# Attention with a FFN of experts: x laid out turned by the host, the normalisation behind the query product, the end of attention in another order

## The chip, the cores and the metric

One core of a Trainium2 chip runs the kernel. The metric is device microseconds of one execution. The kernel before took 1476.31 us, the median of three runs (1475.89 to 1478.78).

## The reference

x has 8 batches of 512 rows of 512 numbers, in float32. Two blocks are added to it, each on a layer norm of what it gets: cross attention to ctx (16 query heads of 32, two key and value heads, rotary positions, a mask on keys), and a FFN of 8 experts, of which each row uses two, with a shared one beside them.

```python
x = x + xattn(layernorm(x), ctx, ctx, mask, wq, wk, wv, wo)
x = x + ffn(layernorm(x), Wr, Wg, Wu, Wd, Sg, Su, Sd, expert_bias)

# layernorm: (x - mean) / sqrt(var + 1e-5), over the last axis
# xattn:     Q = rope(split(query @ wq)); K = rope(split(key @ wk)); V = split(value @ wv)
#            softmax(where(mask == 0, -1e9, Q @ K^T / sqrt(32))) @ V, heads joined, @ wo
# ffn:       two largest of x @ Wr + bias, softmax of the two as weights of
#            (silu(x @ Wg[e]) * (x @ Wu[e])) @ Wd[e]; plus (silu(x @ Sg) * (x @ Su)) @ Sd
```

## The kernel before, in words

The work is tiled by 128 rows: a batch has four tiles of x and four of ctx. Attention runs as a row of bodies, each with the same five programs side by side, one per engine: `start` prepares batch 0 (its q, k and v), `first`, six `middle` and `last` each do the attention of one batch, and `end` finishes the last one. In a batch a loop runs over 64 steps u, which are 16 heads by 4 tiles of queries: TensorE makes scores (L716), VectorE adds the bias and takes the row minimum (L875), ScalarE the exponential (L537), TensorE turns the probabilities (`four`, L628 to 631), and ScalarE or VectorE take them out of PSUM. What else there is to do is hung on these steps by tables, one per engine (`PE_AT`, `DVE_AT`, `ACT_AT`, `SP_AT`, `POOL_AT`): at step u the engine does the entries listed there, in their order. So the order on each engine is written out, and only semaphores hold an engine back. The entries of a batch prepare the *next* batch (kinds `xT`, `q`, `kv`, `kT`, `qT`), and weight, scale and project finished groups of four heads (`out`, `inverse`, `spread`, `att`, `wo`).

A tile of x goes this way in the kernel before. SyncE loads it (`load_x`, L317 to 319). VectorE takes its statistics and moments (`stats_of`, `moments_of`, L812 to 823), GpSimd the inverse deviation by a power of -0.5 (`inverse_root`, L426), VectorE normalises in place (`normalise`, L828), TensorE turns it by four transposes (`turn_x`, entries `xT`) into one of a ring of four PSUM banks, ScalarE rounds it to the type of a fast product (`xT_hi`, L512), VectorE takes what the rounding left (`x_low`: `xT_lo` is the PSUM bank less `xT_hi`, L832), and TensorE multiplies by wq in three products, high by high, low by high, high by low (L671 to 673). VectorE rotates the result (`rotate`, L843 to 846) and GpSimd adds its two parts (L448). There is one `moments` and one `rstd` for all tiles, so a tile's moments wait until the tile before is normalised. Tables: `DVE_AT` has `stats`, `moments`, `xn`, `x_low`, `q`; `PE_AT` has `xT`, `q`.

Beside that, weights of the experts are split into a high and a low half in pieces: SyncE loads a piece (L357), GpSimd splits it (L468, L470), SyncE saves the halves (L362). SyncE also copies the turned queries into stacks (L349) for the scores, in the same queue.

The FFN's programs are generators (`following`), and `next(following)` runs one stretch of them inside the last attention body: loads of the shared weights and constants on SyncE, splits of these weights on GpSimd (L1184, L1188), and in `end` the load of the rows of x that attention has written (`b_x_in`, L1067), their statistics (L1566) and normalisation (L1575). In `end` TensorE turns the last group's inverse sums (L661), multiplies probabilities by values (`weighted`, L735), spreads the inverse over the heads (`spread_inverse`, L667), and VectorE scales (`att`, L898) before the product with wo.

In `start` the weights wq come in 512-column pieces into `probs` (not yet needed), ScalarE rounds them (L577) and VectorE takes the low half (`wq_lo`, L944).

## Time and profile before

| | |
|---|---|
| median of three runs | 1476.31 us |
| profiled execution | 1480.61 us, of which the span of the trace is 1478.8 |
| TensorE busy | 1399.5 us, 95% of the span |
| TensorE's weight loads (beside its products) | 1087.1 us, 74% |
| VectorE busy | 964.2 us, 65% |
| ScalarE busy | 865.6 us, 59% |
| GpSimd busy | 547.8 us, 37% |

The shares are means over stages that differ. `start` lasts to about 58 us, the first batch to 143, the six middle ones to 703, the last to 785 and `end` to 818; then the FFN alone. TensorE (PE) is the fullest engine in the whole, and VectorE (DVE) and ScalarE (ACT) are nearly as full in the middle batches. GpSimd is POOL in the rows, SyncE SP, and SPq is the queue in which SyncE issues DMAs. A row's bracket says how long the engine stood idle ahead of the instruction, and what ended that.

### The profile page before, as it was taken

The numbers are of one execution on the slowest core, as the hardware profiler recorded it, in microseconds if no ns is written. First come the engines' busy times: TensorE is split into PE (matmuls) and PEld (weight loads), VectorE is DVE, ScalarE is ACT, GpSimd is POOL, SyncE is SP. The second block draws the span as 40 slices with busy tenths as digits, with TensorE's granted clock in tenths as the row PEclk, the third lists the DMA queues.
The fourth block names the chain that finished last, engine by engine and source line by source line (L and its number), as shares of the span: only waits on it lengthen the run. The fifth ranks groups of instructions, "written<-read, shape, count | busy, mean of one in ns | idle before, by whom it ended". The sixth has DMA issues, their size and how long they took to land.

```text
span 1478.8 us, 28504 instructions
## 1 busy us (share of the span) xinstructions
PE 1399.5 (95%) x8234; PEld 1087.1 (74%) x8234; DVE 964.2 (65%) x2660; ACT 865.6 (59%) x1994; POOL 547.8 (37%) x670
## 2 busy tenths in 40 slices
PE   5698999999999999999897899999999999999997
PEld 4576777777776777778564677787777888888885
DVE  4687979888798797988765666666653334334332
ACT  1489888888888888888983222222212334344342
POOL 2342332423324233242234342222223555555552
PEclk9799999999999999999998999999999999999999
DMA  5334445464454644544465232222236788886552
GB/s 167 95 110 139 121 139 166 113 178 122 141 152 112 177 130 138 159 118 142 116 183 167 97 86 86 83 84 85 87 122 189 185 200 217 222 193 114 105 85 37
DMA packets 141462, 198.25 MB, mean 134 GB/s; under 512 B 34943, under 2 KB 72575, under 8 KB 141314
## 3 DMA queue, kind: packets, MB, share of 16 engines
q1 hardware_dynamic: 119954, 158.33, 35.2%
q0 software_dynamic: 17952, 33.64, 12.5%
q10 hardware_dynamic: 3408, 4.46, 0.9%
q8 instruction: 74, 1.21, 0.4%
q14 instruction: 74, 0.61, 0.1%
HBM read 97.10 MB, written 69.35 MB: 113 GB/s over the span
## 4 chain that ended last, share of the span: by engine, by line
PE 73%; DVE 6%; ACT 5%; issue 4%; DMA 4%; SPq 4%; POOL 4%; another core or an unknown queue 0%; POOLq 0%; DVEq 0%; ACTq 0%
PE psum L1388 12%; PE psum L1390 12%; PE psum L1389 12%; PE psum L630 10%; PE psum L716 5%; PE psum L735 5%; PE psum L671 3%; PE psum L672 3%; PE psum L673 3%; SPq L349 3%; ACT a_probs L537 2%; PE psum L1455 2%; DVE a_probs L875 2%; ACT a_probsT L543 1%; DMA w_halves<-a_w_lo 1%
## 5 line engine op out<-in xcount | busy, mean ns | idle before, releaser
L537 ACT ACTIVATE a_probs<-a_probs,a_low 128x512 f32<-128x512 f32 x512 | 367.6, 718 | 95.5 <-DVE a_low L875 93.5
L875 DVE CUSTOM_DVE_ANT_0 a_probs<-psum,a_bias 128x512 f32<-128x512 f32 x512 | 347.7, 686 | 74.0 <-PE psum L716 71.5
L630 PE MATMUL psum<-a_ident,a_probs 128*128 128x128 f32 x2048 | 311.5, 275 | 12.7 <-ACT a_probsT L543 6.4
L630 PEld LDWEIGHTS psum<-a_ident,a_probs 128*128 128x128 f32 x2048 | 245.2, 141 | 83.2 <-ACT a_probs L537 33.6
L716 PE MATMUL psum<-a_kT,a_q_stack 128*128 128x512 f32 x512 | 248.0, 486 | 10.1 <-issue 5.6
L543 ACT ACTIVATE a_probsT<-psum 128x512 f32<-128x512 f32 x376 | 218.6, 582 | 4.4 <-PE psum L630 3.6
L1257 POOL DMA_INDIRECT out<-b_y,b_pairs_sb x71 | 113.2, 1594 | 149.8 <-DMA out<-b_y,b_pairs_sb 81.1
L468 POOL CAST a_w_hi<-a_w_raw 128x256 fp32r<-128x256 f32 x96 | 38.2, 398 | 303.2 <-DMA w_halves<-a_w_lo 157.8
L1693 DVE SCALAR_TENSOR_TENSOR b_v_hidden<-b_v_hidden,psum 128x256 f32<-128x256 f32 x71 | 29.9, 421 | 165.6 <-ACT b_v_hidden L1353 83.9
L735 PE MATMUL psum<-a_probsT,a_v 128*32 128x512 f32 x1024 | 118.1, 602 | 0.5 <-ACT a_probsT L543 0.5
L1388 PE MATMUL psum<-b_w,b_vT_hi 128*128 x284 | 117.3, 413 | 0.0
L881 DVE COPY a_probsT<-psum 128x512 f32<-128x512 f32 x136 | 93.3, 686 | 29.2 <-PE psum L630 28.6
L1390 PE MATMUL psum<-b_w,b_vT_lo 128*128 x284 | 111.5, 393 | 0.0
L716 PEld LDWEIGHTS psum<-a_kT,a_q_stack 128*128 128x128 f32 x512 | 98.3, 192 | 17.0 <-issue 9.8
L1389 PE MATMUL psum<-b_w,b_vT_hi 128*128 x284 | 110.7, 390 | 0.0
L1353 ACT ACTIVATE b_v_hidden<-psum 128x256 f32<-128x256 f32 x71 | 27.2, 383 | 131.0 <-PE psum L1390 129.2
L537 ACT ACTIVATION_READ_ACCUMULATOR a_probs<-a_probs,a_low 128x1 f32 x512 | 97.5, 190 | 0.0
L1241 POOL DMA_INDIRECT b_rows<-xn_rows,b_pairs_sb x71 | 73.7, 1038 | 33.9 <-issue 30.6
L1178 POOL DMA_INDIRECT pairs<-b_pair,b_slot x64 | 68.9, 1076 | 35.3 <-DVE b_token L1648 18.7
L735 PEld LDWEIGHTS psum<-a_probsT,a_v 128*32 128x32 f32 x1024 | 30.2, 110 | 67.1 <-issue 65.6
L1168 POOL TENSOR_TENSOR b_rstd<-b_moments,a_half 128x1 f32<-128x1 f32 x32 | 19.4, 606 | 157.5 <-DVE b_moments L1568 157.0
L1297 ACT ACTIVATE b_act_half<-psum 128x512 f32<-128x512 f32 x32 | 19.1, 597 | 96.3 <-PE psum L1390 94.1
(203 smaller groups left out, 3099.6 us busy)
## 6 DMA issues: line engine op xcount, KB each, us to landing
b_w<-w_halves SPq DMA_DIRECT2D x16, 1536.0 KB
a_q_stack<-a_qT_hi SPq DMA_DIRECT2D x256, 64.0 KB, 2.0
a_q_stack<-a_qT_lo SPq DMA_DIRECT2D x256, 64.0 KB, 2.0
w_halves<-a_w_hi SPq DMA_DIRECT2D x96, 128.0 KB, 2.0
w_halves<-a_w_lo SPq DMA_DIRECT2D x96, 128.0 KB, 1.9
a_x_in<-in_x SPq DMA_DIRECT2D x32, 256.0 KB, 3.0
a_ctx_in<-in_ctx SPq DMA_DIRECT2D x32, 256.0 KB, 3.3
a_x_res<-in_x SPq DMA_DIRECT2D x32, 256.0 KB, 3.0
```

What stands on the lines that cost most here:

```text
L537: nc.scalar.activation(probs[:, h % 2, t], probs[:, h % 2, t], ACT.Exp, bias=low[:, h % H, t:t + 1], scale=-1.0, accum_out=total[:, h // G ...
L543: nc.scalar.activation(probsT[:, ring(h, t)], psum[:, t_bank(h, t)], ACT.Copy).then_inc(s["t_freed_act"], 1)
L630: last = nc.tensor.transpose(out[:, P * i:P * (i + 1)], src(i), identity[:])
L716: nc.tensor.matmul(psum[:, t % 2], q_stack[:, stack_slot(h), P * t:P * (t + 1)], kT[:, batch, at // REP], start=True, stop=True).then_inc( ...
L735: last = nc.tensor.matmul(psum[DK * j:DK * (j + 1), OUT, P * t:P * (t + tiles)], v[:, batch, c, DK * (h // REP):DK * (h // REP + 1)], turn ...
L875: nc.vector.tensor_tensor_reduce(probs[:, h % 2, t], psum[:, t % 2], bias[:, t], 1.0, HUGE, ALU.add, ALU.min, low[:, h % H, t:t + 1]).then ...
L881: nc.vector.tensor_copy(probsT[:, ring(h, t)], psum[:, t_bank(h, t)]).then_inc(s["t_freed_vec"], 1)
L1241: pool.indirect_dma_start(out=rows[:, n % X_SLOTS], out_offset=None, in_=xn_all, in_offset=bass.IndirectOffsetOnAxis(ap=pairs_sb[:, n, 0:1 ...
L1257: pool.indirect_dma_start(out=out_all, out_offset=bass.IndirectOffsetOnAxis(ap=pairs_sb[:, n, 0:1], axis=0), in_=y[:, n % Y_SLOTS], in_off ...
L1388: nc.tensor.matmul(out, lh, rh, start=start, stop=False)
L1389: nc.tensor.matmul(out, lh, rl, start=False, stop=False)
L1390: return nc.tensor.matmul(out, ll, rh, start=False, stop=stop)
```

## The change

The host passes x a second time, as `x_turned`: for each tile its four blocks of 128 columns, turned. The turned tile is loaded (`xT_in`), rounded and split from there; TensorE's `xT` entries and their PSUM banks are gone. Normalising is linear in x apart from the deviation: the mean is taken off by taking its column mean off wq once (`mean_of_weights`, four products with a matrix of 1/512, and four subtractions, at the start), and the inverse deviation is multiplied in when q is rotated. x itself is still loaded for the statistics. `rstd` has a column for each tile. At the end, TensorE's spread of the inverse moves between the two halves of the last weighted product; and the stretches of the FFN's program stand at other steps of `last` on SyncE and GpSimd.

```diff
 PE_AT = {
-    1: (('out', -1),), 3: (('inverse', -1),), 5: (('kv', 0), ('xT', 0), ('spread', -1)), 8: (('q', 0),), 10: (('q', 1),), 12: (('q', 2),),
+    1: (('out', -1),), 3: (('inverse', -1),), 5: (('kv', 0), ('spread', -1)), 8: (('q', 0),), 10: (('q', 1),), 12: (('q', 2),),
...
 DVE_AT = {
-    13: (('xn', 1),), 15: (('inverse', 0),), 16: (('q', 0), ('x_low', 1)), 17: (('stats', 2), ('q_low', 2)), 18: (('moments', 2),), 19: (('xn', 2),),
+    15: (('inverse', 0),), 16: (('q', 0), ('x_low', 1)), 17: (('stats', 2), ('q_low', 2)), 18: (('moments', 2),), 
...
         def load_x(b, t):
-            wait_count(sp, s["xT_filled"], b * TT + (TT + t - 1))
+            wait_count(sp, s["xT_split"], b * TT + (TT + t - 1))
+            sp.dma_start(xT_in[:, t % 2], xT_rows[b * TT + (TT + t)]).then_inc(xT_loaded[t % 2], 16)
+            wait_count(sp, s["stats_ready"], b * TT + (TT + t - 1))
             sp.dma_start(x_in[:, t % 2], x_rows[b * TT + (TT + t)]).then_inc(x_loaded[t % 2], 16)
...
             if part == "start":
...
-                load_x(b, 0)
-                load_ctx(b, 0)
                 for c in range(DC):
                     sp.dma_start(probs[:, 0, c], wq[P * c:P * (c + 1)]).then_inc(wq_in[c // 2], 16)
-                load_x(b, 1)
-                load_ctx(b, 1)
+                for t in range(2):
+                    load_ctx(b, t)
+                    load_x(b, t)
...
             if part == "end":
-                next(following)
...
-                if part == "last" and u in (43, 46, 53):
+                if part == "last" and u in (25, 31, 33, 58):
                     next(following)
...
         def inverse_root(b, t):
             pool.wait_ge(s["moments_ready"], upto(b, "xT", t))
-            nc.gpsimd.tensor_tensor(rstd[:], moments[:, 1:2], half[:], ALU.pow).then_inc(s["rstd_ready"], 1)
+            alone(pool, s["passed"])
+            wait_count(pool, s["q_rotated"], upto(b, "q", t) - TT)
+            nc.gpsimd.tensor_tensor(rstd[:, t:t + 1], moments[:, 1:2], half[:], ALU.pow).then_inc(s["rstd_ready"], 1)
...
-                if part == "last" and u in (51, 56, 58):
+                if part == "last" and u in (31, 38, 39):
                     next(following)
...
         def turned_x(part, b, t):
-            act.wait_ge(s["xT_filled"], upto(b, "xT", t))
+            act.wait_ge(xT_loaded[t % 2], b * 32 + (48 + 16 * (t // 2)))
             wait_count(act, s["q_filled"], upto(b, "q", t - 1))
-            nc.scalar.activation(xT_hi[:], psum[:, ring_bank(part, "xT", t)], ACT.Copy).then_inc(s["xT_rounded"], 1)
+            nc.scalar.activation(xT_hi[:], xT_in[:, t % 2], ACT.Copy).then_inc(s["xT_rounded"], 1)
...
-        def turn_x(part, b, t):
-            pe.wait_ge(s["xn_ready"], upto(b, "xT", t))
-            four(in_ring(part, b, "xT", t), lambda i: x_in[:, t % 2, P * i:P * (i + 1)], ident).then_inc(s["xT_filled"], 1)
+        def mean_of_weights():
+            pe.wait_ge(s["half_ready"], 2)
+            for c in range(DC):
+                pe.wait_ge(wq_in[c // 2], 32)
+                last = nc.tensor.matmul(psum[:, 1], ones[:], probs[:, 0, c], start=(c == 0), stop=(c == DC - 1))
+            last.then_inc(s["mean_filled"], 1)
...
             for c in range(TT):
+                if c == TT // 2 and between is not None:
+                    between()
                 for j in range(GH):
...
-            wait_count(dve, s["xn_ready"], n - 1)
+            wait_count(dve, s["rstd_ready"], n - 1)
...
-        def normalise(b, t):
-            dve.wait_ge(s["rstd_ready"], upto(b, "xT", t))
-            nc.vector.tensor_scalar(x_in[:, t % 2], x_in[:, t % 2], moments[:, 0:1], rstd[:, 0:1], ALU.subtract, ALU.mult).then_inc(s["xn_ready"], 1)
-
         def x_low(part, b, t):
             dve.wait_ge(s["xT_rounded"], upto(b, "xT", t))
-            nc.vector.tensor_tensor(xT_lo[:], psum[:, ring_bank(part, "xT", t)], xT_hi[:].bitcast(F32), ALU.subtract).then_inc(s["xT_split"], 1)
+            nc.vector.tensor_tensor(xT_lo[:], xT_in[:, t % 2], xT_hi[:].bitcast(F32), ALU.subtract).then_inc(s["xT_split"], 1)
...
+        def times(out, src, table, scale):
+            if scale is None:
+                return nc.vector.tensor_tensor(out, src, table, ALU.mult)
+            return nc.vector.scalar_tensor_tensor(out, src, scale, table, ALU.mult, ALU.mult)
...
-            rotate(psum[:, product_bank(part, t)], rope_q, t, H, q[:, 1 - par, t], q_sin[:]).then_inc(s["q_rotated"], 1)
+            dve.wait_ge(s["rstd_ready"], upto(b, "xT", t))
+            rotate(psum[:, product_bank(part, t)], rope_q, t, H, q[:, 1 - par, t], q_sin[:], rstd[:, t:t + 1]).then_inc(s["q_rotated"], 1)
...
-                for t in range(2):
-                    stats_of(b, t)
-                    moments_of(b, t)
-                    normalise(b, t)
+                dve.wait_ge(s["mean_filled"], 1)
+                for c in range(DC):
+                    nc.vector.tensor_tensor(probs[:, 0, c], probs[:, 0, c], psum[:, 1], ALU.subtract).then_inc(s["wq_centred"], 1)
                 x_low(part, b, 0)
...
+                for t in range(2):
+                    stats_of(b, t)
+                    moments_of(b, t)
...
-        sp.wait_ge(attention["xT_filled"], TILES)
+        sp.wait_ge(attention["stats_ready"], TILES)
```

VectorE in a middle batch, around the moments of the third tile (`a_moments`), in the order of the kernel before; the L875 pairs are the minima of two steps' scores:

```order
L821 BN_AGGR a_moments<-a_stats 128x2
L823 TENSOR_SCALAR a_moments<-a_moments 128x1
L875 ISA a_probs,a_low<-psum,a_bias 128x512
L875 ISA a_low 128x1
L828 TENSOR_SCALAR a_x_in<-a_x_in,a_moments,a_rstd 128x512
```

and after:

```order
L824 BN_AGGR a_moments<-a_stats 128x2
L826 TENSOR_SCALAR a_moments<-a_moments 128x1
L879 ISA a_probs,a_low<-psum,a_bias 128x512
L879 ISA a_low 128x1
L879 ISA a_probs,a_low<-psum,a_bias 128x512
```

The normalisation, which needs the deviation, no longer stands one pair of minima behind the moments; the next minimum does.

SyncE at the end of attention, from the store of the third tile's rows (`x_rows`) on; `a_w_hi` and `a_w_lo` are the halves of the experts' pieces, before:

```order
L337 DMA x_rows<-a_x_res 128x512
L362 DMA w_halves<-a_w_hi 128x256
L362 DMA w_halves<-a_w_lo 128x256
L357 DMA a_w_raw<-in_L_ffn_Wu 128x256
L357 DMA a_w_raw<-in_L_ffn_Wd 128x256
L362 DMA w_halves<-a_w_hi 128x256
L362 DMA w_halves<-a_w_lo 128x256
L362 DMA w_halves<-a_w_hi 128x256
L362 DMA w_halves<-a_w_lo 128x256
L1067 DMA b_x_in<-x_rows 128x512 x8
L333 DMA a_x_res<-in_x 128x512 x2
```

and after:

```order
L338 DMA x_rows<-a_x_res 128x512
L363 DMA w_halves<-a_w_hi 128x256
L363 DMA w_halves<-a_w_lo 128x256
L358 DMA a_w_raw<-in_L_ffn_Wu 128x256
L358 DMA a_w_raw<-in_L_ffn_Wd 128x256
L1070 DMA b_x_in<-x_rows 128x512 x8
L363 DMA w_halves<-a_w_hi 128x256
L363 DMA w_halves<-a_w_lo 128x256
L363 DMA w_halves<-a_w_hi 128x256
L363 DMA w_halves<-a_w_lo 128x256
L334 DMA a_x_res<-in_x 128x512 x2
```

The eight loads of the FFN's first rows stand ahead of the last two saves and no longer behind them.

TensorE in `end`, from the last turns of probabilities to the first product with wo, before:

```order
L630 MATMUL psum<-a_ident,a_probs 128x128 x12
L661 MATMUL psum<-a_ident_r,a_inverse_hl 8x128 x4
L735 MATMUL psum<-a_probsT,a_v 32x512 x16
L667 MATMUL psum<-a_inverseT,a_pick 128x512
L1384 MATMUL psum<-a_ident,b_xn 128x128 x8
L671 MATMUL psum<-a_wo_hi,a_attT_hi 128x512
```

and after:

```order
L632 MATMUL psum<-a_ident,a_probs 128x128 x12
L667 MATMUL psum<-a_ident_r,a_inverse_hl 8x128 x4
L743 MATMUL psum<-a_probsT,a_v 32x512 x8
L673 MATMUL psum<-a_inverseT,a_pick 128x512
L743 MATMUL psum<-a_probsT,a_v 32x512 x8
L1387 MATMUL psum<-a_ident,b_xn 128x128 x8
L677 MATMUL psum<-a_wo_hi,a_attT_hi 128x512
```

The spread (`a_inverseT,a_pick`) has moved from behind the weighted product to between its halves.

## Rows read from the trace of the kernel before

**Rows 1.** The page: the chain that ended last by engine; GB/s in 40 slices.

```profile
PE 73%; DVE 6%; ACT 5%; issue 4%; DMA 4%; SPq 4%; POOL 4%; another core or an unknown queue 0%; POOLq 0%; DVEq 0%; ACTq 0%
...
GB/s 167 95 110 139 121 139 166 113 178 122 141 152 112 177 130 138 159 118 142 116 183 167 97 86 86 83 84 85 87 122 189 185 200 217 222 193 114 105 85 37
```

**Rows 2.** Busy times of one middle batch: us, then PE, PEld, DVE, ACT, POOL, clock, DMA, GB/s.

```profile
329.00:423.00 94.00, 92.75 (x648) 70.12 (x646) 79.31 (x225) 81.38 (x200) 31.56 (x54) 1.00 0.49 141
```

**Rows 3.** Timeline of TensorE: start us, us, engine, line, operation, count.

```profile
349.05 0.60 PE L630 MATMUL psum<-a_ident,a_x_in 128*128 128x128 f32 x4
349.48 0.60 PE L630 MATMUL psum<-a_ident,a_probs 128*128 128x128 f32 x4
```

**Rows 4.** Timeline of VectorE, the third tile's normalisation in two middle batches.

```profile
360.25 0.55 DVE L828 TENSOR_SCALAR a_x_in<-a_x_in,a_moments,a_rstd 128x512 f32<-128x512 f32 x1 [2.40 <-POOL a_rstd L426]
...
639.85 0.55 DVE L828 TENSOR_SCALAR a_x_in<-a_x_in,a_moments,a_rstd 128x512 f32<-128x512 f32 x1 [2.58 <-POOL a_rstd L426]
```

**Rows 5.** VectorE's waits, 143 to 703: total us, times, longest.

```profile
DVE a_x_in L828 <- POOL a_rstd L426: 13.6, 8, 2.6
```

**Rows 6.** TensorE's waits in the batch of 329 to 423.

```profile
PE psum L716 <- DVE a_low L875: 0.6, 1, 0.6
```

**Rows 7.** The tile a_inverse_hl: ns minimum, median and maximum, first and last start.

```profile
L890 DVE TENSOR_TENSOR a_inverse_hl<-a_inverse,a_inverse_hl x32: 174/176/1147, 78.8 to 787.2; 128x16 fp32r<-128x16 f32 x32
```

**Rows 8.** The groups by line: busy us, mean ns, idle before.

```profile
L1595 DVE SCALAR_TENSOR_TENSOR b_hidden<-b_act_half,psum 128x512 f32<-128x512 f32 x32 | 22.0, 688 | 20.0 <-issue 12.4 <-PE psum L1390 5.8 <-remote 1.8
```

**Rows 9.** Timeline of GpSimd and VectorE at two places.

```profile
444.82 1.28 POOL L453 TENSOR_TENSOR a_attT_lo<-a_att,a_attT_hi 128x512 fp32r<-128x512 f32 x1 [2.64 <-ACT a_attT_hi L552]
444.99 1.15 DVE L890 TENSOR_TENSOR a_inverse_hl<-a_inverse,a_inverse_hl 128x16 fp32r<-128x16 f32 x1
...
371.84 1.28 POOL L448 TENSOR_TENSOR a_q<-a_q,a_q_sin 128x512 f32<-128x512 f32 x1 [4.25 <-DVE a_q_sin L846]
372.35 0.69 DVE L832 TENSOR_TENSOR a_xT_lo<-psum,a_xT_hi 128x512 fp32r<-128x512 f32 x1
```

**Rows 10.** Timeline of a middle batch: SyncE's queue, x_low, and the turn of k.

```profile
351.50 0.58 SPq L319 DMA_DIRECT2D a_x_in<-in_x  x1
...
353.09 0.68 DVE L832 TENSOR_TENSOR a_xT_lo<-psum,a_xT_hi 128x512 fp32r<-128x512 f32 x1
...
356.56 0.51 SPq L349 DMA_DIRECT2D a_q_stack<-a_qT_hi  x1
...
365.76 0.34 PE L648 MATMUL psum<-a_ident_r,a_k_stack 128*128 128x128 f32 x2 [0.36 <-DVE a_xT_lo L832]
```

**Rows 11.** Timeline of TensorE in the start.

```profile
10.78 1.91 PE L641 MATMUL psum<-a_wkv,a_ctx_in 128*128 128x128 f32 x8
17.93 0.77 PE L671 MATMUL psum<-a_wq_hi,a_xT_hi 128*128 128x512 f32 x1 [5.24 <-DVE a_wq_lo L944]
...
37.25 0.47 PE L671 MATMUL psum<-a_wq_hi,a_xT_hi 128*128 128x512 f32 x1 [0.42 <-DVE a_xT_lo L832]
```

**Rows 12.** Timeline of the end of attention, all engines.

```profile
779.50 0.69 DVE L875 CUSTOM_DVE_ANT_0 a_probs<-psum,a_bias 128x512 f32<-128x512 f32 x1
...
782.62 4.53 POOL L1188 TENSOR_TENSOR b_su_lo<-b_raw,b_su_hi 128x2048 fp32r<-128x2048 f32 x1 [0.15 <-POOL b_su_hi L1184]
...
785.65 1.54 DVE L888 CAST a_inverse_hl<-a_inverse 128x16 fp32r<-128x16 f32 x1
...
787.95 5.28 PE L735 MATMUL psum<-a_probsT,a_v 128*32 128x512 f32 x32
...
793.91 3.79 SPq L1067 DMA_DIRECT2D b_x_in<-x_rows  x8
...
796.78 0.69 DVE L1566 BATCH_NORM_STATS2 b_stats<-b_x_in 128x6 f32<-128x512 f32 x1 [9.26 <-DMA b_x_in<-x_rows]
797.96 0.55 POOL L1168 TENSOR_TENSOR b_rstd<-b_moments,a_half 128x1 f32<-128x1 f32 x1 [4.92 <-DVE b_moments L1568]
...
800.72 0.69 DVE L898 TENSOR_TENSOR a_att<-psum,a_spread 128x512 f32<-128x512 f32 x1
```

More of the change, by code:

```diff
@@ L127, in tables, with attention_phase @@
     )
-def attention_phase(nc, ctx, psum, k, x_rows, ctx_rows, mask, wq, wk, wv, wo, x2_rows, wg, wu, wd, halves):
+def attention_phase(nc, ctx, psum, k, x_rows, xT_rows, ctx_rows, mask, wq, wk, wv, wo, x2_rows, wg, wu, wd, halves):
     base = (nc.sbuf_base + 31) // 32 * 32
@@ L233, in upto @@
         return b * per + (ahead * per + i + 1)
-    RINGED = ("xT", "kv", "kT", "qT", "inverse", "spread")
+    RINGED = ("kv", "kT", "qT", "inverse", "spread")
     line = []
@@ L721, in turn_probs, with weighted @@
             four(out, lambda c: probs[:, h % 2, t, P * c:P * (c + 1)], ident).then_inc(s["t_filled"], 1)
-        def weighted(b, par, g, t, tiles):
+        def weighted(b, par, g, t, tiles, between=None):
             n = TT * (GH * g + GH - 1) + t + tiles
@@ L787, in body @@
                     if TT * (GH * HG - 1) + after >= H * TT:
-                        weighted(b, par, -1, t, tiles)
-                spread_inverse(part, b, -1)
+                        weighted(b, par, -1, t, tiles, lambda: spread_inverse(part, b, -1))
                 for t in range(TT):
@@ L1788, in build @@
         psum = ctx.enter_context(nc.psum_tensor("psum", [P, 8, 512], F32))
-        shared, *attention = attention_phase(nc, ctx, psum, k, tiles(x.rearrange("b l d -> (b l) d")), ctx_in.rearrange("n p c t -> n p (c t)"), mask, wq, wk, wv, wo, tiles(x2), wg, wu, wd, halves)
+        shared, *attention = attention_phase(nc, ctx, psum, k, tiles(x.rearrange("b l d -> (b l) d")), x_turned.rearrange("n p c t -> n p (c t)"), ctx_in.rearrange("n p c t -> n p (c t)"), mask, wq, wk, wv, wo, tiles(x2), wg, wu, wd, halves)
         ffn = ffn_phase(nc, ctx, psum, shared, k, tiles(x2), tiles(xn), tiles(out_rows), xn, out_rows, wr, sg, su, sd, expert_bias, pairs, halves, tile_table)
```

48 lines of the change are left out of this document (22 added, 26 removed), and 6 rows, old and new, of the table PE_AT.

## Prediction

> **What bounds the kernel now.** I read the chain of work that ended last first: 73% of it is TensorE [rows 1], so work taken off TensorE is worth its own time as long as nothing else comes up behind it. Next the busy times by stretch: in one middle batch TensorE is busy 92.75 of 94.00 us, at full clock, VectorE 79.31 and ScalarE 81.38 [rows 2]. One batch follows the next after (639.85 - 360.25) / 3 = 93.2 us [rows 4]. Last I read the timeline at the places that the change touches. Three things are to be seen there. The turns of x stand in TensorE's full stream: the next group starts 0.43 us after one begins [rows 3]. VectorE, in order, stands still for the deviation of the third tile: 2.40 us in one batch, 13.6 us over the six middle ones, eight waits [rows 4, 5]. And at the end of attention VectorE's last scaling runs only at 800.72, because the FFN's first normalisations stand ahead of it and their x was requested at 793.91 [rows 12].
>
> **The change part by part.** The sum is made against the profiled execution: 1480.6 us, a span of 1478.8 and 1.8 around it; the median of the three runs is 4.3 lower, and the forecast is brought down by as much at the end.
>
> *Turns of x.* Four groups of four transposes less per batch, in the seven batches that prepare a next one: 4 x 7 x 0.43 = 12.0 us, all of it in the saturated stream. **-12.0.** The four of the start are counted with the start.
>
> *The wait for the deviation.* The normalisation is gone from VectorE's order, and the deviation is first asked for by the rotation. The nearest thing that still waits is the moments of the fourth tile, five steps later in the order, some 6 us after the old wait. The wait's 13.6 us are VectorE's; TensorE has slack from scores computed ahead, and in the batch of rows 2 it idles 0.6 us, once, for VectorE's minima [rows 6]. I take 1.0 us for each of six batches, that stall and some of what trails it. **-6.0**, bounds 0 and -13.6.
>
> *VectorE's work.* Four normalisations of 0.55 us go per batch [rows 4]. The rotation keeps its three instructions: a scalar_tensor_tensor from PSUM over 128x512 takes 688 ns [rows 8], and a tensor_tensor from PSUM of that size 0.69 [rows 9], so the scale costs nothing. Of 7 x 4 x 0.5 = 14 us most lies beside TensorE; at a batch's start, where VectorE ends last, I count 0.3 per batch. **-2.0**, bounds 0 and -14.
>
> *The low half of x* now reads two SBUF tensors where it read PSUM and SBUF. Rows 9 show what may come of that: a VectorE subtraction of two SBUF tensors, 176 ns as a rule [rows 7], took 1.15 us from 444.99 while GpSimd's subtraction ran from 444.82 to 446.10. The x_low at 372.35, which reads PSUM, ran in 0.69 right through GpSimd's addition that lasted to 373.12; in the new form it would wait 0.77. Such a meeting is likely for the tiles that follow a rotation, since the rotation starts GpSimd's sum. At most three per batch on the path give 7 x 3 x 0.77 = +16.2, and none gives 0. Nearer to the slack that VectorE has, I take 0.43 per batch. **+3.0.** The Trainium skill, "SBUF — State Buffer", section "SBUF: two separate sides", calls it an exclusive lock: a VectorE instruction with two SBUF inputs and a GpSimd one that reads SBUF shut each other out for a whole instruction. By that rule alone the term is +16.2, by the old form's row 0; the trace agrees that the lock exists (1.15 against 0.176).
>
> *SyncE's queue.* Four more loads of 256 KB per batch, issued ahead of x's own, and the wait of the fourth x moves from TensorE's turn to VectorE's x_low of the second tile. Behind it stand two weight loads, then the q stacks of the next group. SyncE was there at 351.50; x_low ends at 353.77; the stacks went out at 356.56 [rows 10]. So it waits 2.3 us and takes some 1.4 for the loads, and the stacks keep 1.4 of slack; the weight pieces come 2.7 us later, and GpSimd's sum and k halves behind them. TensorE turns those k halves at 365.76 [rows 10], 9.2 us after the stacks went out. Cost 0, and if the cover is gone, 1 to 4 us a batch (a rival below).
>
> *The start.* wq is now loaded ahead of x and ctx and no longer behind their first tiles; the first ctx had come by 10.78 [rows 11], so I put wq at about 11. Its column mean is four fp32 products of 512 columns. The kv product's eight passes over 128 columns took 1.91 [rows 11]. The mean's eight over 512 columns are four times that, 7.6 us at that clock, and half of it at the upper level. So 15 to 16.5 for its end, then four subtractions at a pace of 0.6 and two more VectorE steps: the first q product starts at 18.5 to 20 in place of 17.93. From there to the fourth took 37.25 - 17.93 = 19.3, 6.4 a tile, with statistics, root, normalisation and turn in the loop. Now the loop is VectorE's own work: the rotation, x_low and the statistics at 0.7 for each 512 columns read [rows 9], 2.1 to 2.9, and about 1.5 for k and v, 4.3 a tile. But the first round also carries the statistics moved behind the weights. I take 1 lost and two rounds shorter by 2.1. **-3.3**, bounds +2.6 and -6.
>
> *The end of attention.* The last minimum is done at 779.50 + 0.69 = 780.2 [rows 12]. x of the FFN is requested right behind it and two weight loads, about 781.5 and no longer behind the saves of the last pieces; the first tile lands 796.78 - 793.91 = 2.9 later, 784.4. All eight are 2.1 MB, 9.4 us at 222 GB/s, the busiest slice [rows 1]. The save of piece 10 is now issued behind them; I take it to land with the last of them, about 791.4, and only then GpSimd splits piece 11 (1.2, as a 128x512 subtraction in rows 9) and takes the first root, at 792.7. From that root to the scaling it was 800.72 - 797.96 = 2.8 [rows 12], so the scaling comes at 795.6. **-5.1**, bounds 0 and -8.9 (straight behind the weighted product, 787.95 + 5.28, less 1.4 that it starts earlier). The spread between its halves is off that path. The Trainium skill, "DMA: Bandwidth & Descriptors", section "Queues, rings and completion order", says that each DMA engine takes descriptors in ring order, which is why the save would be late; were it not, it would land 2.9 after its issue at 786, and the scaling come at 793.0 (-7.7). No row here shows the two behind each other.
>
> *GpSimd's splits of the shared weights* move from the last steps to the middle of the last batch. There the low half's 4.53 us may meet VectorE's inverse, as it met one at 785.65, where a cast as small as the subtraction of rows 7 took 1.54 [rows 12]. That one goes, another may come: **+1.0**, bounds -1.4 and +4.5.
>
> Sum: -12.0 - 6.0 - 2.0 + 3.0 - 3.3 - 5.1 + 1.0 = -24.4. 1480.6 - 24.4 = 1456.2, and 4.3 lower for the median: **1452**. A middle batch then takes 93.2 - 1.7 - 1.0 - 0.3 + 0.4 = 90.6.
>
> **The rivals.** (a) The lock takes the gain: x_low waits on three tiles a batch, on the path, +16.2 for +3.0: 1465. For it: rows 9, and that the meeting is built into the order. Against: ScalarE's high half may be there before the rotation ends, and then x_low starts first. (b) Every wait goes: the full 13.6, no lock, and the scaling straight behind the product: 7.6 + 3.0 + 3.8 more, 1438. For it: each is a bound of the sum; against: VectorE at 79 and ScalarE at 81 of 94 leave TensorE no free run. (c) What TensorE gives up turns into waiting for ScalarE or VectorE, and only start and end remain: -3.3 - 5.1 + 1.0, 1469. Against it: both have over 12 us to spare. (d) Slower: SyncE's wait for x_low of the second tile makes the weight pieces late, GpSimd handles k behind them, and TensorE stands at the turn of k. From 24.4 / 7 = 3.5 us a batch on it eats all; at 4 a batch, with the deviation's 6.0 lost too, it is -24.4 + 28 + 6.0: 1486. For it: only 1.4 us of slack at the stacks; against: the 9.2 us that the k halves have. That the change doesn't do what it says would look like (c).
>
> **How the numbers follow.** Forecast 0.47, (a) 0.20, (b) 0.20, (c) 0.06, (d) 0.05, no change at all 0.02. The range 1437 to 1470 holds the forecast's own (1445 to 1459), (a) and (c), and half of what (b) may be. What can't be told from no change is 0.2%, 3 us. Faster: forecast, (a), (b) and nearly all of (c), 0.92; within 0.03; slower 0.05.
>
> **What would show it.** No x turns on TensorE and batches 90.6 us apart; no VectorE idle for the deviation before the fourth tile's moments; x_low over 0.7 us where GpSimd runs; the fourth q product of the start near 34; x of the FFN requested near 781.5 less what came before, and the last scaling some 14 us behind it; in the last batch an inverse cast or subtraction of over 1 us beside the split. Wrong would be batches still 92 us or more apart, a new TensorE wait at the turn of k, or a save that holds the roots to the old moment.

## The result, and the profile after

The changed kernel took 1472.72 us, the median of 12 runs (1471.23 to 1476.77), against 1476.38 before (12 runs, 1473.12 to 1480.70): a ratio of 0.9972, 95% interval 0.9964 to 0.9981, which is 4.1 us less. 24 less were forecast. The profiled executions lie further apart (1480.61 and 1471.23) than the medians: the one of before is among its slowest runs, the one of after is its fastest. A stage of the traces can therefore be read to some 2 us at best, and where less than that matters the ratios of the runs decide.

First the stages, read from the timelines of VectorE: it takes 512 minima (L875, after L879), one per step, so the start of the first, the 65th, the 449th and the last of them mark the batches, and the last scaling (`a_att`, L898, after L902) marks the end of attention. All in us:

| | first minimum | first batch | six middle | last, to the last minimum | from it to the last scaling | last scaling at |
|---|---|---|---|---|---|---|
| before | 50.23 | 89.36 | 556.35 | 83.56 | 21.22 | 800.72 |
| after | 46.58 | 88.30 | 553.03 | 89.93 | 16.06 | 793.90 |
| difference | -3.65 | -1.06 | -3.32 | +6.37 | -5.16 | -6.82 |

The start and the end came as forecast in their sums, the seven batches that lose TensorE's turns gave 4.4 in place of the 17, and the last batch lost 6.4. The rest of the 9.4 us between the spans (1478.8 and 1469.4) lies in the FFN, whose code is the same: 678.1 and 675.5 us from the last scaling on.

The page of after, the chain that ended last by engine (compare [rows 1]), and one line of its table of DMA issues (KB each, median us from issue to landing):

```profile
PE 81%; DVE 7%; ACT 4%; issue 4%; SPq 2%; DMA 2%; POOL 1%; DVEq 0%; POOLq 0%; ACTq 0%
...
w_halves<-a_w_lo SPq DMA_DIRECT2D x96, 128.0 KB, 1.9
```

TensorE's share of the chain rose from 73 to 81%, and still its freed time is not in the result. The busy times of after in the stretch of [rows 2] (us; PE, PEld, DVE, ACT, POOL; clock, DMA share, GB/s), of 552 us of its middle batches, and of 552 us of those of before:

```profile
329.00:423.00 94.00, 91.72 (x640) 68.24 (x633) 79.34 (x222) 81.31 (x200) 32.12 (x54) 1.00 0.51 153
...
138.00:690.00 552.00, 537.53 (x3704) 401.81 (x3704) 464.62 (x1299) 479.35 (x1170) 187.98 (x312) 1.00 0.51 152
...
143.00:695.00 552.00, 543.61 (x3781) 409.43 (x3782) 465.15 (x1314) 477.31 (x1161) 182.54 (x312) 1.00 0.49 140
```

In 552 us TensorE is idle 14.5, where it was idle 8.4 before. What it waits for there, from its waits (us in total, times, longest), against [rows 6]:

```profile
PE psum L677 <- issue: 7.1, 11, 0.9
PE psum L722 <- DVE a_low L879: 3.3, 7, 0.6
PE psum L667 <- DVE a_qT_lo L834: 1.7, 6, 0.5
```

The first row is new: TensorE stands before the query products. The timeline of a middle batch shows for what (start us, us, engine, line, operation):

```profile
352.71 0.15 DVE L826 TENSOR_SCALAR a_moments<-a_moments 128x1 f32<-128x1 f32 x1
357.92 0.55 POOL L427 TENSOR_TENSOR a_rstd<-a_moments,a_half 128x1 f32<-128x1 f32 x1
358.90 0.74 POOL L471 TENSOR_TENSOR a_w_lo<-a_w_raw,a_w_hi 128x256 fp32r<-128x256 f32 x1
359.15 1.04 DVE L830 TENSOR_TENSOR a_xT_lo<-a_xT_in,a_xT_hi 128x512 fp32r<-128x512 f32 x1
359.60 1.74 POOL L449 TENSOR_TENSOR a_q<-a_q,a_q_sin 128x512 f32<-128x512 f32 x1
366.36 1.28 POOL L449 TENSOR_TENSOR a_q<-a_q,a_q_sin 128x512 f32<-128x512 f32 x1 [4.10 <-DVE a_q_sin L839]
366.81 1.39 DVE L830 TENSOR_TENSOR a_xT_lo<-a_xT_in,a_xT_hi 128x512 fp32r<-128x512 f32 x1
368.30 0.47 PE L677 MATMUL psum<-a_wq_hi,a_xT_hi 128*128 128x512 f32 x1 [0.86 <-issue]
```

The low half that begins at 366.81 stands still until GpSimd's sum is over (366.36 + 1.28 = 367.64), ends at 368.20, and TensorE begins 0.10 later, after 0.86 idle. The rows at 359 show it both ways round: this low half begins under the split of an experts' piece, which is over at 358.90 + 0.74 = 359.64, and takes 1.04; and the sum that begins under the low half takes 1.74 in place of 1.28. So it is not the sum alone that a low half can meet. All 32 low halves, by line (busy us, mean ns), in the changed kernel:

```profile
L830 DVE TENSOR_TENSOR a_xT_lo<-a_xT_in,a_xT_hi 128x512 fp32r<-128x512 f32 x32 | 28.6, 892 | 3.0 <-ACT a_xT_hi L514 3.0
L839 DVE SCALAR_TENSOR_TENSOR a_q<-psum,a_rstd,a_rope_q 128x512 f32<-128x512 f32 x32 | 23.9, 746 | 0.9 <-PE psum L679 0.9
```

From PSUM a low half took 0.68 to 0.69 [rows 9, 10]; now the mean is 0.892.

In the last batch, the timeline of GpSimd, SyncE and TensorE:

```profile
742.38 1.89 POOL L1187 CAST b_sg_hi<-b_raw 128x2048 fp32r<-128x2048 f32 x1
744.35 4.61 POOL L1191 TENSOR_TENSOR b_sg_lo<-b_raw,b_sg_hi 128x2048 fp32r<-128x2048 f32 x1
748.91 0.40 POOL L469 CAST a_w_hi<-a_w_raw 128x256 fp32r<-128x256 f32 x1
...
750.16 0.35 SPq L363 DMA_DIRECT2D w_halves<-a_w_hi  x1
752.42 0.43 SPq L1094 DMA_DIRECT2D b_router_raw<-in_L_ffn_Wr  x1
755.42 1.16 SPq L350 DMA_DIRECT2D a_q_stack<-a_qT_hi  x2
...
759.30 0.79 PE L722 MATMUL psum<-a_kT,a_q_stack 128*128 128x512 f32 x1 [5.48 <-DMA a_q_stack<-a_qT_lo]
759.89 0.63 PE L677 MATMUL psum<-a_wo_hi,a_attT_hi 128*128 128x512 f32 x1
...
762.39 0.39 PE L677 MATMUL psum<-a_wo_hi,a_attT_hi 128*128 128x512 f32 x1
```

and the busy times of a stretch behind that wait:

```profile
759.30:762.00 2.70, 2.70 (x9) 2.21 (x9) 0.70 (x2) 0.81 (x2) 2.41 (x1) 0.50 0.44 108
```

GpSimd splits a shared weight for 6.6 us and only then the experts' piece; SyncE, in order, stands for that piece's save until 750.16, then issues two pieces and six constants, and only at 755.42 the q stacks, for which TensorE stands 5.48 us. Behind that wait TensorE's granted clock is 0.50 for 2.7 us, its lower level of 1.2 GHz, and a product takes 0.63 in place of 0.39; at half the clock these 2.7 us cost about 1.3 (an estimate from the two rows). Together that is about the last batch's +6.4.

The end and the start, from the timelines (the first row of the start is the mean of wq):

```profile
779.66 3.75 SPq L1070 DMA_DIRECT2D b_x_in<-x_rows  x8
783.45 0.91 SPq L363 DMA_DIRECT2D w_halves<-a_w_hi  x1
783.89 1.26 POOL L454 TENSOR_TENSOR a_attT_lo<-a_att,a_attT_hi 128x512 fp32r<-128x512 f32 x1 [1.50 <-ACT a_attT_hi L554]
783.97 1.21 DVE L892 CAST a_inverse_hl<-a_inverse 128x16 fp32r<-128x16 f32 x1
784.40 0.76 SPq L363 DMA_DIRECT2D w_halves<-a_w_lo  x1
790.22 0.40 POOL L469 CAST a_w_hi<-a_w_raw 128x256 fp32r<-128x256 f32 x1 [5.07 <-DMA w_halves<-a_w_lo]
793.90 0.68 DVE L902 TENSOR_TENSOR a_att<-psum,a_spread 128x512 f32<-128x512 f32 x1
...
7.61 5.54 PE L640 MATMUL psum<-a_probs,a_ones 128*128 128x512 f32 x8 [7.61 <-DMA a_probs<-in_L_xattn_wq]
17.02 0.47 PE L677 MATMUL psum<-a_wq_hi,a_xT_hi 128*128 128x512 f32 x1 [2.98 <-DVE a_wq_lo L945]
32.92 0.47 PE L677 MATMUL psum<-a_wq_hi,a_xT_hi 128*128 128x512 f32 x1 [0.51 <-DVE a_xT_lo L830]
```

### The profile page after: what moved, and what is told of

It is laid out like the page before. It is cut to its first block, busy times and chain, and to the rows that moved or that the text cites. A ratio compares the mean times of both kernels' runs of the same rounds, so it can differ in the third digit from the quotient of the medians.

```text
span 1469.4 us, 28271 instructions
## 1 busy us (share of the span) xinstructions
PE 1389.0 (95%) x8114; PEld 1073.0 (73%) x8114; DVE 960.9 (65%) x2632; ACT 865.7 (59%) x1994; POOL 553.6 (38%) x671
## 4 chain that ended last, share of the span: by engine, by line
PE 81%; DVE 7%; ACT 4%; issue 4%; SPq 2%; DMA 2%; POOL 1%; DVEq 0%; POOLq 0%; ACTq 0%
PE psum L1391 13%; PE psum L1393 13%; PE psum L1392 12%; PE psum L632 12%; PE psum L722 7%; PE psum L743 5%; PE psum L677 4%; PE psum L678 4%; PE psum L679 4%; PE psum L1458 2%; ACT a_probs L539 2%; DVE a_probs L879 2%; PE psum L647 2%; PE psum L1487 1%; ACT a_probsT L545 1%
## 5 line engine op out<-in xcount | busy, mean ns | idle before, releaser
L879 DVE CUSTOM_DVE_ANT_0 a_probs<-psum,a_bias 128x512 f32<-128x512 f32 x512 | 346.4, 686 | 95.1 <-PE psum L722 92.5
L469 POOL CAST a_w_hi<-a_w_raw 128x256 fp32r<-128x256 f32 x96 | 41.5, 432 | 331.0 <-DMA w_halves<-a_w_lo 158.4
```

What stands on the lines that cost most here:

```text
L879: nc.vector.tensor_tensor_reduce(probs[:, h % 2, t], psum[:, t % 2], bias[:, t], 1.0, HUGE, ALU.add, ALU.min, low[:, h % H, t:t + 1]).then ...
```

## The experiments

Ratios are to the kernel before, run beside each; a hundredth is 14.8 us. A distance between two experiments is the difference of their ratios, good to some 2 to 4 us by the intervals. "Back" and "late" name the steps of the FFN's stretches in the last batch.

**1. The last batch's stretches at their old steps.**

```diff
-                if part == "last" and u in (25, 31, 33, 58):   # SyncE
+                if part == "last" and u in (43, 46, 53, 58):
-                if part == "last" and u in (31, 38, 39):       # GpSimd
+                if part == "last" and u in (51, 56, 58):
```

> The changed kernel with the FFN's stretches of the last batch back at their old steps on SyncE (43, 46, 53, and the request for the FFN's x at 58) and on GpSimd (51, 56, 58). In the trace of the changed kernel the last quarter of the last batch takes 27.99 us against 21.28 before. Theory A: this is the price of the move. GpSimd splits a shared weight for 6.7 us ahead of a piece, the save of that piece stands in SyncE's queue ahead of the q stacks, and TensorE waits 5.5 us for a stack. Then that quarter is back at about 21.3 here, some 2 to 3 us of it are lost again behind the last minimum, where the shared split meets the inverse as it did before, and the time is 1472.7 - 6.7 + 2.5 = about 1468.5. Rival B: the quarter is long because work that has to be done anyway was moved into it; then what is won there is lost in full in the end, and the time stays at 1472 to 1473.

Measured 0.9945 (0.9931 to 0.9958), 4.0 us below the changed kernel. To the last minimum the last batch takes 83.24 us, and 18.01 more to the last scaling (89.93 and 16.06). SyncE issues the first of those stacks in time, and TensorE's longest wait of the last quarter, 751 to 773, is 0.3:

```profile
746.73 1.15 SPq L350 DMA_DIRECT2D a_q_stack<-a_qT_hi  x2
```

```profile
PE psum L632 <- ACT a_probsT L545: 0.3, 1, 0.3
```

Theory A holds: 6.7 us back, 2.0 of them lost in the end. The edit moves two links of the chain at once, the split ahead of a piece's save and the six constants, which take SyncE 3.0 us from 752.42 to the stacks at 755.42. What each is worth alone no run shows.

**2. The wait for the deviation put back, without the normalisation.**

```diff
+                if kind == "xn":                                 # entries xn at 3, 13, 19, 24 of DVE_AT
+                    dve.wait_ge(s["rstd_ready"], upto(b, "xT", i))
```

> The changed kernel with VectorE waiting for the deviation where its normalisation stood, without the instruction. Theory A (the forecast's step): that wait was worth 1.0 us of each of six batches on the path, so the time rises by about 6 to 1478.7, and by 13.6 at most. Rival B: the wait is filled from VectorE's slack, since scores are computed six steps ahead; VectorE then idles some 13 us for the deviation again, its waits for TensorE's scores shrink by as much, and the time stays within 1 us of 1472.7.

Measured 1.0201 (1.0178 to 1.0224), some 34 us above the changed kernel: both theories missed. The six middle batches take 579.95 us. VectorE's waits in the middle batches, and one of them on the timeline:

```profile
DVE a_probs L879 <- POOL a_rstd L427: 31.0, 9, 5.7
```

```profile
362.99 0.68 DVE L830 TENSOR_TENSOR a_xT_lo<-a_xT_in,a_xT_hi 128x512 fp32r<-128x512 f32 x1
364.55 0.44 SPq L358 DMA_DIRECT2D a_w_raw<-in_L_ffn_Wd  x1
366.80 0.15 DVE L826 TENSOR_SCALAR a_moments<-a_moments 128x1 f32<-128x1 f32 x1
367.71 0.40 POOL L469 CAST a_w_hi<-a_w_raw 128x256 fp32r<-128x256 f32 x1 [5.29 <-DMA a_w_raw<-in_L_ffn_Wd]
371.77 0.55 POOL L427 TENSOR_TENSOR a_rstd<-a_moments,a_half 128x1 f32<-128x1 f32 x1
372.54 0.69 DVE L879 CUSTOM_DVE_ANT_0 a_probs<-psum,a_bias 128x512 f32<-128x512 f32 x1 [4.87 <-POOL a_rstd L427]
```

The wait put back is not the old wait: the rows of the changed kernel above have 357.92 - 352.86 = 5.1 us from the end of a moment to its root, where VectorE had stood 2.40 for it [rows 4]. SyncE now stands for the low half of x (over at 362.99 + 0.68 = 363.67), issues the fourth tile's loads and only at 364.55 the next piece; GpSimd splits that piece when it has come (367.71), and the root, behind it and behind the sum and k, begins at 371.77. VectorE stands 4.87 us here, and six of the nine waits are over 4.6. The new load's wait is affordable only because the deviation is no longer waited for where it was.

**3. Three quarters of the turns left out of the kernel before.**

```diff
-            four(in_ring(part, b, "xT", t), lambda i: x_in[:, t % 2, P * i:P * (i + 1)], ident)
+            nc.tensor.transpose(in_ring(part, b, "xT", t)[:, 0:P], x_in[:, t % 2, 0:P], ident[:])   # not in the start
```

> The kernel before with one transpose in place of four in each of the seven batches' turns of x: three quarters of x's turn are left out of the computation, all waits, roundings and the normalisation stay. Theory A (the forecast's step): TensorE is saturated and each transpose is worth its 0.107 us, so 3 x 4 x 7 x 0.107 = 9.0 us go: 1476.4 - 9.0 = 1467.4. Rival B: TensorE runs ahead and then stands for the minima, the rounding and the low half of x all the same, and of the nine at most a third is seen: 1473.4 or more.

Measured 0.9991 (0.9982 to 1.0000): 1.3 and at most 2.7 of the 9.0 us. TensorE's turns were worth little in the kernel before. One thing stays open: in this run's trace the six middle batches take 552.73 us, 2.5 less than in the trace of experiment 4 (555.27), which leaves them as they were, and the last batch with the end takes 3.2 more than before (85.67 and 22.29). A part of the 9.0 may so have been won there and lost behind; one trace of each is too little to say.

**4. The end alone, on the kernel before:** SyncE's stretch at 58 in place of the start of `end`, and the spread between the halves.

> The kernel before with only two parts of the change: the FFN's x is requested at step 58 of the last batch, ahead of the last saves, and the spread stands between the halves of the last weighted product. The splits and loads of the shared weights stay at their old steps. Theory A: the scaling behind the last minimum comes about 5 us earlier, as the forecast had it, nothing is lost in the last batch, and the time is 1476.4 - 5 = 1471.4. Rival B: the early request gains only because the shared splits are out of GpSimd's way; without that the first root still waits for the last piece, and the gain is under 1.5 us: 1475 or more.

Measured 0.9989 (0.9980 to 0.9998), 1.6 us, just above B's 1.5 and far from A's 5. From the last minimum to the last scaling it is 18.51 (21.22 before). The shared split now stands on the inverse's cast, by the timeline:

```profile
783.97 4.50 POOL L1188 TENSOR_TENSOR b_su_lo<-b_raw,b_su_hi 128x2048 fp32r<-128x2048 f32 x1
784.94 3.56 DVE L888 CAST a_inverse_hl<-a_inverse 128x16 fp32r<-128x16 f32 x1
```

**5. GpSimd's sum behind the next low half** (e10, on experiment 1):

```diff
             pool.wait_ge(s["q_rotated"], upto(b, "q", t))
+            if t + 1 < TT:
+                pool.wait_ge(s["xT_split"], upto(b, "xT", t + 1))
```

> The changed kernel with the last batch's stretches back (1469.5), and GpSimd's sum of a rotated tile waits for the low half of the next x tile, so that the two no longer meet. Theory A (rival (a) of the prediction): the lock of the two costs 0.36 and 0.71 us on the two low halves that meet a sum, TensorE's waits at the q products shrink by as much, 0.5 to 1.0 a batch over seven: 1463 to 1466. Rival B: the low half comes late mainly because it stands behind the rotation, not because it is slowed: within 1.5 us of 1469.5, with low halves of 0.68 us in the trace all the same.

Measured 0.9907 (0.9888 to 0.9925), 5.6 us below experiment 1. Theory A holds. The low halves, by line:

```profile
L833 DVE TENSOR_TENSOR a_xT_lo<-a_xT_in,a_xT_hi 128x512 fp32r<-128x512 f32 x32 | 23.0, 718 | 2.9 <-ACT a_xT_hi L517 2.9
```

Experiment 1 has 909 ns in this row: 32 x 0.191 = 6.1 us went from VectorE, and about as much from the time. TensorE's wait at the query products falls from 6.2 us in experiment 1 to 1.5 in the middle batches:

```profile
PE psum L680 <- issue: 1.5, 7, 0.3
```

(The expectation's 0.36 was the low half at 359, which meets a piece's split and not the sum.)

**6. x turned by TensorE, the normalisation still behind the product** (e9, on experiment 1): `turn_x`, its entries and its PSUM banks as in the kernel before but from raw x, x_turned not loaded.

> The changed kernel with the last batch's stretches back (1469.5) and x turned by TensorE again, from x as it was loaded, without the normalisation ahead of it: the normalisation still stands behind the query product, the low half reads PSUM again, and x_turned isn't loaded. Theory A (the forecast): the four turns are worth 1.7 us a batch and the low half's meetings 0.4 the other way, so the time rises by 7 x 1.3 = 9 and more, to 1479. Rival B: TensorE's time is worth nothing by itself (three quarters of the turns left out gave 0.9 us): the time stays within 2.5 us of 1469.5, and may fall, since SyncE's four loads a batch and the low half's meetings with GpSimd go as well.

Measured 0.9907 (0.9888 to 0.9925): without the host's turn it is 5.6 us faster than with it (experiment 1), and equal to experiment 5. Busy times of the middle batches, of this run and then of experiment 5:

```profile
138.00:690.00 552.00, 549.17 (x3832) 415.68 (x3831) 463.33 (x1311) 483.27 (x1180) 183.54 (x314) 1.00 0.49 142
```

```profile
138.00:690.00 552.00, 541.54 (x3733) 405.45 (x3734) 464.83 (x1306) 482.24 (x1178) 184.43 (x314) 1.00 0.52 153
```

With the turns TensorE is idle 2.8 us, without them 10.5, and the six middle batches take 548.4 and 549.2. What the host saves TensorE, TensorE waits. The two runs differ in more than the turns, as the host's has four more loads a batch, low halves that read SBUF, and the later sum; so they give the worth of the host's turn with its price, and experiment 3 that of the turns alone.

**7. The low half ahead of the rotation** (on experiment 1; entries ('x_low', t + 1), ('q', t)).

> The changed kernel with the last batch's stretches back (as in the first experiment, 1469.5) and, in VectorE's order, the low half of the next x tile ahead of the rotation of a tile and no longer behind it, for tiles 1, 2 and 3. In the trace of the changed kernel TensorE stands before the q products some 9 us over the six middle batches, because the low half waits for the rotation, and then runs up to 1.39 us while GpSimd adds. Theory A: these waits are the larger part of what TensorE's freed time turned into; with the low half ahead they go and the meeting with GpSimd's sum with them, about 1.0 to 1.2 us in each of seven batches: 1462. Rival B: TensorE is no bound any more, a wait that goes is replaced by the next one (minima, inverse), or the later rotation holds the q products itself, and the time stays within 1.5 us of 1469.5.

Measured 1.0111 (1.0088 to 1.0135): both missed, some 25 us the wrong way. VectorE stands for ScalarE's high half, as the first row of its waits in the middle batches that names it shows:

```profile
DVE a_xT_lo L830 <- ACT a_xT_hi L514: 24.1, 24, 1.9
```

With GpSimd's later sum as well it was the same:

> Both edits, the low half ahead of the rotation and GpSimd's sum behind the next low half, with the last batch's stretches back. Both theories: with the low half ahead of the rotation the sum's wait is already over, so the time is that of the low half first alone, within 1.5 us. Should it be lower by over 2 us, the sum meets something else than the low half.

Measured 1.0112 (1.0094 to 1.0130).

**8. The shared weights split behind the last q stacks** (SyncE 25, 37, 38, 58; GpSimd 44, 48, 49), with TensorE's turn (e11), and with the host's turn and the later sum (e14).

> As the run with x turned by TensorE behind which the normalisation stands (e9_turn_on_pe, 1465.4, ratio 0.9907), with the FFN's stretches of the last batch on SyncE at steps 25, 37, 38 and 58 and on GpSimd at 44, 48 and 49: the shared weights are split behind the last q stacks, and before the last pieces. Theory A: what cost the changed kernel 6.7 us in the last batch was only that the splits stood ahead of a save with q stacks behind it in SyncE's queue, so here the last quarter stays at 21.3; and the splits no longer meet the inverse, so the stretch from the last minimum to the last scaling is that of the changed kernel, 16 us, and not the 18.8 of e9: about 2.5 us less, 1463. Rival B: the splits hold a piece and the pieces hold the residuals in the same queue, so that the last quarter grows by more than 2.5 us: 1465 or more.

> The changed kernel with both repairs: GpSimd's sum behind the next low half, and the shared weights split behind the last q stacks (SyncE at 25, 37, 38, 58; GpSimd at 44, 48, 49). Theory A: as e10_sum_later (1465.4) less the 2.5 us between the last minimum and the last scaling: 1463, equal to e11 within 1.5 us, which says once more that the host's turn is worth nothing while VectorE sets the pace. Rival B: the four loads more a batch or the later sum make it slower than e11 by 2 us or more.

Measured 0.9904 (0.9889 to 0.9920) and 0.9908 (0.9894 to 0.9922). From the last minimum to the last scaling they take 16.81 and 16.38 us, but the last batch 84.64 and 85.09, so of the 2.5 us only a part is left, less than the runs can tell. The two are equal once more.

**9. Less work for VectorE:** the statistics over 64 of 512 columns, with the host's turn (experiment 5) and with TensorE's (experiment 6).

> x turned by the host, GpSimd's sum behind the next low half (e10_sum_later, 1465.4), and the statistics of x over 64 of its 512 columns: the rest of the statistics is left out of the computation, so VectorE has 4 x 0.6 us less per batch and no other engine has less or more. TensorE is idle there 10.5 of 552 us in the middle batches. Theory A: VectorE's order sets the pace of the three quarters in which x is prepared, and what the turns gave back TensorE waits for it; then 0.8 to 1.5 us a batch go, 6 to 10 us: 1455 to 1459. Rival B: another engine or TensorE's own order sets that pace: within 2 us of 1465.4.

> The same short statistics (the rest of them left out of the computation) in the kernel in which TensorE turns x behind which the normalisation stands (e9_turn_on_pe, 1465.4). TensorE is idle there only 2.8 of 552 us in the middle batches. Theory A: TensorE sets the pace here, so VectorE's 2.4 us a batch are worth at most 0.5 of it, under 3 us: 1462 to 1465.4; the difference between this run and the one before is what the host's turn is worth once VectorE is out of its way, 5 to 8 us. Rival B: VectorE sets the pace here too, and the time falls as far as in the run before.

Measured 0.9908 (0.9893 to 0.9922) and 0.9899 (0.9885 to 0.9914): VectorE's load alone isn't the pace, and the theory behind the expectation falls.

**10. Two buffers for the high half of x,** on e14 (ScalarE rounds at 27, 36, 48 and waits for the product two tiles back), with the low half behind the rotation and ahead of it.

> The changed kernel with both repairs (e14_host_split_late, 1464.7), and two buffers for the high half of x, so that ScalarE rounds a tile (at its steps 27, 36 and 48 in place of 31, 44 and 54) without waiting for the product of the tile before; the low half stays behind the rotation and itself waits for that product. Theory A: the round trip through ScalarE and VectorE was the pace; without ScalarE in it TensorE's waits at the q products (some 4.7 us over six batches, 2.8 more than with the turns on TensorE) go, 0.5 us a batch: 1461 to 1462. Rival B: the low half is late because VectorE comes to it only behind the rotation, whatever ScalarE does: within 1.5 us of 1464.7.

> As e15, with the low half of the next tile ahead of the rotation on VectorE, and GpSimd's sum without its extra wait, since the low half is over before the sum can begin. With one buffer that order cost 25 us (e7_low_first), because VectorE stood 24 us for ScalarE's high half. Theory A: with the high half there in time the whole round trip is the low half's 0.69 us, TensorE's waits at the q products vanish, and with them the larger part of the 10 us that the turns gave back: 1456 to 1460. Rival B: the rotation now comes 0.7 us later and holds the next product of the tile behind (there is one PSUM bank for them), and the scores wait for minima as before (14 us over the middle batches): 1463 or more.

Measured 0.9912 (0.9896 to 0.9927) and 0.9910 (0.9896 to 0.9923), both as e14. In the second, TensorE's waits in the middle batches no longer have a row at the query products, and the row of the scores has grown (3.4 in experiment 5):

```profile
PE psum L722 <- DVE a_low L881: 8.4, 14, 0.8
```

One wait goes, another takes its place.

**11. Less work for ScalarE, and for both:** the rounding of x over 64 columns (on e14), with the short statistics too (on e14, and on e11).

> As e14_host_split_late (1464.7), with ScalarE's high half of x over 64 of 512 columns behind the start: the rest of the rounding is left out of the computation, so ScalarE has some 4 x 0.4 us less per batch. Theory A: ScalarE, the next fullest engine (482 of 552 us), sets the pace of the quarters in which x is prepared: 1.0 us and more a batch, 1456 to 1458. Rival B: it stands some 60 us of 552 for minima, so its load is not the pace: within 2 us of 1464.7.

> The same with the statistics over 64 columns too (both are left out of the computation beyond these), so VectorE has 2.4 and ScalarE 1.6 us less a batch, and TensorE is still idle some 10 us in the middle batches. Theory A: minima and exponentials hand on to each other, and only both together set the pace: 1.0 to 1.5 us a batch, 1454 to 1458. Rival B: the order of the steps itself (scores six steps ahead in two PSUM banks) holds the batches at 91 us, whatever the load: within 2 us of 1464.7, and the cause stays open.

> Both left out in the same way in e11_turn_split_late (1464.1), where TensorE turns x and is idle 2.8 of 552 us. Theory A: TensorE sets the pace here, at most 0.5 us a batch can go: 1461 to 1464, and the distance to the run before is what the host's turn is worth with the other engines out of its way. Rival B: it falls as far as the run before.

Measured 0.9893 (0.9877 to 0.9910), 0.9866 (0.9850 to 0.9883) and 0.9882 (0.9865 to 0.9900). ScalarE relieved alone is 2.2 us below e14, which the intervals don't separate. With both engines relieved 6.2 us go from e14, of the 7 to 10 that A asked for, and 3.2 from e11, as its A had it. The host's turn is then ahead by 2.4 us, which the intervals don't separate. The second run's middle batches:

```profile
138.00:690.00 552.00, 544.59 (x3764) 406.27 (x3762) 458.91 (x1315) 475.32 (x1185) 187.01 (x317) 1.00 0.52 154
```

TensorE is still idle 7.4 us there. So VectorE and ScalarE together hold a part of the pace; what holds the rest, I can't say. The order of the steps, scores six steps ahead that are handed from TensorE to VectorE, to ScalarE and back, is left as a guess that no run tested.

## Why the prediction was wrong, point by point

- **Turns of x, -12.0: the step that failed.** It took a TensorE that is busy 92.75 of 94.00 us for one whose every microsecond counts. Experiments 5 and 6 put the host's turn, with its price, at 0 (within some 2 us), experiment 3 three quarters of the turns at 0 to -2.7. The middle batches stand 553.03 / 6 = 92.2 us apart, and 92 or more was the prediction's own sign of being wrong. [Rows 3] showed that the next group follows at once, not that it would have come earlier. Experiments 5 and 6 show what became of the time: with the turns TensorE is idle 2.8 of 552 us, without them 10.5, in batches of the same length. Three engines hand each step's scores on to each other, and all are between 84 and 99% busy [rows 2]; that this ring holds the pace fits, but no run shows which of its steps does.
- **The wait for the deviation and VectorE's work, -6.0 and -2.0:** held as a sum where the turn stays as it was, in part by luck. Experiment 6, the normalisation moved alone, takes 548.4 in the middle batches for 556.35, -8.0, and 88.40 for 89.36 in the first. The terms apart were not measured: experiment 2 was to do so and measured another wait. One part was mis-sized: the scale isn't free. The rotation's multiplication took 0.746 us in place of the 0.69 forecast, and its two halves 0.475 in place of the 0.414 of before, together 32 x (0.06 + 2 x 0.06) = 5.8 us of VectorE.
- **The low half, +3.0:** the mechanism held, the size was 5.6 (experiments 1 and 5), inside the bounds of 0 and 16.2, nearly twice the value taken. This was a third of what rival (a) feared, which still left the turns their 12.0. The Trainium skill, "SBUF — State Buffer", section "SBUF: two separate sides", has the loser of the pair block for the whole instruction; the rows at 359 and 366 agree, in either order of the two engines (a low half of 1.39 in place of 0.69, a sum of 1.74 in place of 1.28).
- **SyncE's queue, 0:** held for TensorE, and the stacks of the middle batches weren't late. Its price, pieces and roots some 2.5 us later (5.1 us in place of 2.5 from the third tile's moment to its root), was hidden by the part of the change that moved the deviation (experiment 2).
- **The start, -3.3:** the sum held, -3.65, its parts did not, which is luck. wq's first columns had come by 7.61, not about 11, and the mean took 5.54 from there. The forecast read the kv product's 1.91 [rows 11] as one at the clock's lower level, but the granted clock of before is 1.00 from 10.70 to 12.80. The first product came at 17.02, earlier than the 18.5 to 20 of the forecast, and from there to the fourth tile's it took 15.9 in place of 19.3: 0.9 and 3.4 won, where 1 lost and 4.2 won were forecast.
- **The end, -5.1:** held in the whole, -5.16. The request came 1.1 us after the last minimum's end, the scaling 14.2 after it (14 forecast). The save of the low half, issued at 784.40 behind the eight loads, landed about 790.2, 5.8 after its issue, where such saves land 1.9 after it as a rule; the forecast's 791.4 for a request at 781.5 is about the same distance behind. But the -5.1 is not the end's alone: with the splits at their old steps it is 2.7 in the stage and 1.6 in the time (experiment 4), where the split meets the inverse.
- **GpSimd's splits, +1.0, bounds -1.4 and +4.5: the other step that failed.** Only the meeting with VectorE was priced, and no inverse met a split: the one cast over 1 us, 1.21 at 783.97, met another subtraction (783.89). That a piece's save behind a 6.6 us split holds SyncE, which then issues six constants ahead of the q stacks, wasn't seen: +6.4 in the last batch, and 4.0 net of what the move gives the end (experiment 1). Rival (d) had late pieces that hold TensorE, but in the middle batches and at the turn of k.
- Made again afterwards, without the turns' 12.0, with the low half at 5.6 and the last batch at 6.4, the sum is -6.0 - 2.0 + 5.6 - 3.3 - 5.1 + 6.4 = -4.4, against the -4.1 measured. The range reached no further than just above rival (c), 1469, in which the turns turn into waits. That part of it came; the 8.0 of VectorE, which (c) gave up too, came as well, and the low half and the last batch took more than that away. Rivals (b) and (d) didn't come; late pieces like those of (d) show in experiment 2, where they hold the root and not the turn of k.

## What to carry to other kernels

Time taken from the fullest engine is not yet time won: where several engines hand work on to each other and all are over four fifths busy, leave the work out once, as a test, before it is moved elsewhere. Moving work on one engine moves every queue that waits for it: follow the next instruction of each queue behind it to whoever waits for that, above all where saves and loads share one in-order queue. And an operand moved from PSUM to SBUF can cost an engine its freedom from GpSimd; here the faster kernels, 0.9904 to 0.9912, kept the turn on TensorE or had the low half over before GpSimd's sum.

## What the runs showed of the hardware that I had not expected

- A multiplication with a per-partition scalar from SBUF took some 60 ns more than the plain multiplication of before, in both sizes: 746 and 686 ns over 128x512, 475 and 414 over 128x256; with an immediate scalar it is 688 [rows 8].
- A cast of 16 columns took 3.56 us beside a subtraction of GpSimd (experiment 4): it ended as GpSimd did.
- A wait put back at its old place cost 34 us in a kernel whose other queues had moved; taking it away, with the normalisation, had given 8.0 in the middle batches.
